# The v projection of a one-core transformer layer: three one-pass products in place of one float32 product

**Trace summary.** The page is one execution under the profiler, slowest core; times in us unless marked ns, Lnnn a source line. Parts: engine busy times, 40 slices in busy tenths (PEclk is TensorE's granted clock), DMA queues, the critical chain, the costliest instruction groups (busy, mean ns, idle before and its releaser), DMA issues.

```text
span 1987.4 us, 57849 instructions
## 1 busy us (share of the span) xinstructions
PE 1809.2 (91%) x21893; PEld 1238.4 (62%) x21893; DVE 1538.1 (77%) x3289; ACT 1047.6 (53%) x2081; POOL 904.8 (46%) x828
## 2 busy tenths in 40 slices
PE   2589999999999999999999999999999999999975
PEld 1356666666666666666666666666666666666644
DVE  3668787778888778888887888887788887878743
ACT  1246555555654555655555565555556555555633
POOL 4324454354544345454444545543454554444322
PEclk9689999999999999999999999999999999999968
DMA  1331233332233333223333312333332233333220
GB/s 58 85 87 43 58 97 97 97 87 64 57 88 97 97 94 76 63 63 97 97 98 91 77 53 74 98 97 98 90 76 64 65 98 97 98 93 71 57 53 22
DMA packets 111473, 157.68 MB, mean 79 GB/s; under 512 B 9890, under 2 KB 61859, under 8 KB 111268
## 3 DMA queue, kind: packets, MB, share of 16 engines
q1 hardware_dynamic: 111268, 154.45, 31.1%
HBM read 35.40 MB, written 16.78 MB: 26 GB/s over the span
## 4 chain that ended last, share of the span: by engine, by line
PE 52%; DMA 15%; SPq 12%; DVE 11%; issue 4%; ACT 4%; POOL 1%; DVEq 0%; ACTq 0%; POOLq 0%
DMA k_st<-parts 14%; SPq L301 12%; PE bank_p L921 7%; PE bank_p L905 6%; PE bank_o L1005 5%; PE bank_s L963 5%; PE bank_o L963 5%; PE bank_s L979 5%; PE bank_s L955 4%; PE bank_o L955 4%; PE bank_s L985 4%; PE bank_t L898 3%; PE bank_t L1021 3%; DVE rms_v L656 2%; PE bank_p L894 2%
## 5 line engine op out<-in xcount | busy, mean ns | idle before, releaser
L564 ACT ACTIVATE prob<-bank_s 128x512 f32<-128x512 f32 x512 | 305.1, 596 | 127.5 <-PE bank_s L985 124.3
L409 POOL TENSOR_TENSOR parts<-rest,parts 128x512 bf16<-128x512 f32 x128 | 150.3, 1174 | 396.5 <-ACT parts L506 396.5
L445 ACT ACTIVATE v_own<-bank_p 128x256 f32<-128x256 f32 x128 | 48.4, 378 | 402.8 <-PE bank_p L905 402.8
L985 PEld LDWEIGHTS bank_s<-q_st,k_st 99*128 99x128 bf16 (+1 forms) x4096 | 188.5, 100 | 79.0 <-issue 26.1
L668 DVE TENSOR_REDUCE smax<-bank_o 128x4 f32<-128x512 f32 x256 | 172.0, 686 | 62.1 <-PE bank_o L963 61.8
L979 PE MATMUL bank_s<-mask_b,ident_b 128*128 128x512 bf16 x512 | 199.7, 390 | 8.8 <-DMA q_st<-neg_p 8.8
L985 PE MATMUL bank_s<-q_st,k_st 99*128 99x64 bf16 (+1 forms) x4096 | 207.3, 194 | 0.0
L668 DVE TENSOR_REDUCE smax<-bank_s 128x4 f32<-128x512 f32 x256 | 175.0, 688 | 33.5 <-PE bank_s L963 32.2
L399 POOL TENSOR_SCALAR x_in<-x_in,mv,rstd 128x256 f32<-128x256 f32 x128 | 169.8, 1336 | 5.8 <-POOL rstd L391 5.8
L955 PE MATMUL bank_s<-mask_a,ident_b 128*128 128x512 bf16 x256 | 105.6, 412 | 69.4 <-DMA k_st<-parts 69.4
L417 POOL TENSOR_TENSOR xT_lo<-xT,xT_hi 128x512 fp32r<-128x512 f32 x64 | 81.7, 1277 | 178.6 <-DVE xT_hi L745 178.6
(11 more groups left out here) (128 smaller groups left out, 4443.8 us busy)
## 6 DMA issues: line engine op xcount, KB each, us to landing
q_st<-parts SPq DMA_DIRECT2D x192, 256.0 KB, 5.3
k_st<-parts SPq DMA_DIRECT2D x192, 256.0 KB, 6.3
x_in<-x SPq DMA_DIRECT2D x32, 512.0 KB, 8.7
x<-x SPq DMA_DIRECT2D x32, 512.0 KB, 3.5
out<-x SPq DMA_DIRECT2D x32, 512.0 KB, 3.0
q_st<-neg_p SPq DMA_DIRECT2D x96, 16.0 KB, 2.1
xT<-wqkT SPq DMA_DIRECT2D x1, 512.0 KB
w_v<-wvT SPq DMA_DIRECT2D x1, 256.0 KB
```

The costliest lines, as they stand in the source:

```text
L564: nc.scalar.activation(prob[n % 3][:, :, :].rearrange("p h q -> p (h q)"), bank_s[n % 2][:, :], ACT.Exp).then_inc(prob_ready, 1)
L985: last = nc.tensor.matmul(dst[P - (hi - lo):P, WINDOW * j:WINDOW * j + WINDOW], k[0:ROWS, h, lo:hi], q[0:ROWS, h, WINDOW * i:hi], start=Fa ...
```

**Old kernel.**

| what | value |
| --- | --- |
| median of 3 runs | 1986.74 us (1979.76 to 1988.9) |
| profiled execution, its own time / span | 1989.42 us / 1987.4 us |
| granted TensorE clock, mean | 0.953 |
| TensorE products (PE) busy | 1809.2 us (91%) |
| weight loads (PEld) busy | 1238.4 us (62%) |
| VectorE (DVE) busy | 1538.1 us (77%) |
| ScalarE (ACT) busy | 1047.6 us (53%) |
| GpSimd (POOL) busy | 904.8 us (46%) |
| chain that ended last: PE / DMA / SPq / DVE | 52% / 15% / 12% / 11% |

**Reference program.**

```python
x = x + attn(layernorm(x));  x = x + ffn(layernorm(x))

def attn(x):                                   # x: 32 x 512 x 256, float32
    q = rmsnorm(proj(wq_w, wq_b), qn_w)        # proj(w, b) = x @ w.T + b, split into heads
    k = rmsnorm(proj(wk_w, wk_b), kn_w)
    v = proj(wv_w, wv_b)
    scores = where(allowed, q @ k.T * scale, -inf)   # window of 64, causal
    return softmax(scores) @ v @ wo_w.T + wo_b

def ffn(x):                                    # xr, xk: mixes of x and x shifted by a token
    return sigmoid(xr @ W_r.T) * (square(relu(xk @ W_k.T)) @ W_v.T)
```

**Modification.** The weight of v is loaded into the second half of `xr`, which is free at the start, and split there once into a high and a low part. Each token tile's v is then six one-pass products (two halves of the channels, three pairs of parts) of 256 columns, in place of two float32 products. VectorE now also waits for the v products before it overwrites the high part of x.

```diff
-        w_v = sb("w_v", [P, KT, D])
+        w_v_hi = sb("w_v_hi", [P, KT, D], FP32R)
+        w_v_lo = sb("w_v_lo", [P, KT, D], FP32R)
...
-        w_qk, w_k = xT, xr[:, :, 0:D]
+        w_qk, w_k, w_v = xT, xr[:, :, 0:D], xr[:, :, D:2 * D]
...
-            for w, w_hi, w_lo in ((w_qk, w_qk_hi, w_qk_lo), (w_k, w_k_hi, w_k_lo)):
+            for w, w_hi, w_lo in ((w_qk, w_qk_hi, w_qk_lo), (w_k, w_k_hi, w_k_lo), (w_v, w_v_hi, w_v_lo)):
                 const(nc.vector.tensor_copy(w_hi[:, :, :], w[:, :, :]))
                 const(nc.vector.tensor_tensor(w_lo[:, :, :], w[:, :, :], w_hi[:, :, :].bitcast(FP32),
                                               ALU.subtract))
...
                         dve.wait_ge(qk_done, count)
+                        dve.wait_ge(v_done, count)
                 nc.vector.tensor_copy(xT_hi[:, k, :], xT[:, k, :]).then_inc(xT_hi_ready, 1)
...
-                token_product(bank_p[1][:, 0:D], lambda k: xT[:, k, P * t:P * t + P], w_v, True, v_done)
+                for k in range(KT):
+                    for x_half, w_half in ((xT_hi, w_v_hi), (xT_hi, w_v_lo), (xT_lo, w_v_hi)):
+                        last = nc.tensor.matmul(
+                            bank_p[1][:, 0:D], x_half[:, k, P * t:P * t + P], w_half[:, k, :],
+                            start=(k == 0 and x_half is xT_hi and w_half is w_v_hi),
+                            stop=(k == KT - 1 and x_half is xT_lo))
+                last.then_inc(v_done, 1)
```

**Estimate beforehand.** The prediction took TensorE to bound the stretch where the change acts, with VectorE nearly as full. A gain of 6 us less about 1 us for the weight split gave 5 us, so 1982 us, range 1971 to 1994.

**Effect.** About level: a run takes 0.34% more time than it did.

The changed kernel takes 1993.82 us (median of 20 runs, 1989.47 to 1999.8); the kernel before, in as many runs, 1987.77 us. The ratio is 1.0034, 95% interval 1.0020 to 1.0047: slower, by about 7 us, where 5 us less had been forecast. The profiled execution took 1997.52 us (span 1995.7 us, granted clock 0.949).

What follows compares the result with a forecast made beforehand.

Steps and rivals of the forecast that it cites:

- The cost of a v tile, 0.87 us in the new form against 1.06 us: On TensorE's chain: six one-pass products at 0.13 to 0.17 us each, a tile at 0.76 to 1.0 us, likely 0.87.
- the prediction's way to a slower kernel: On TensorE: weight loads can't overlap, products take 190 ns or more, a tile over 1.14 us; 1999 us; over 0.5% slower: 0.15.
- What the first and the last token tile of a pass gain goes into waits: Tile 0 precedes the wait for the stacked k, tile 3 that for the maxima's rows; their gains go into those waits.
- One tile's gain a pass on the path, 0.19 us or 6 us in all: Between the maxima: tile 1's gain counts, tile 2's mostly ends in VectorE's backlog; 0.19 us times 32 is 6 us.
- The split of the weight at the start, 1 us: At the kernel's start, splitting v's weight into high and low parts adds about 1 us.

**Why the prediction was wrong.**

The main cause of the slowdown: TensorE now waits longer for the stacked k, which DMAs must deliver before a pass takes its first maxima: 2.5 us on average in place of 2.1. Behind that wait the chip grants it 1.2 GHz in more passes and for longer. Of the 29 passes in the middle of each trace, 23 had such a stretch before and 27 after; those in which it took up most of the first 8 us rose from 3 to 6. A pass with a low stretch took 58.6 us before against 57.1 us without. With small products filling the wait, the clock behind it stayed at 2.4 GHz in every one of these passes, and the kernel took 1947 us with the float32 product and 1945 us with the three one-pass products. As far as four runs of each resolve it, the loss is gone, and both are 2% faster.

- **The cost of a v tile, 0.87 us in the new form against 1.06 us: right.** The chain showed 0.90 us. The products follow each other every 0.12 us, so the prediction's way to a slower kernel, weight loads that pace the products at 0.19 us, did not come true. The kernel ended slower another way, which the prediction did not have.
- **What the first and the last token tile of a pass gain goes into waits, and that was taken as free: this is the step that failed.** The time does go into the wait for the stacked k, but that wait has a price. A longer one is followed by a low clock more often, and the half-speed stretch behind it lies on the path. With only the first tile in the new form, which could gain nothing elsewhere, the wait grew by 0.37 us, the clock was full in 2 passes of 29, and the kernel was slower by 0.38% (0.04% to 0.73%, so by itself this time is weak evidence), as much as with the whole change (0.34%). The sign was on the page before: a mean granted clock of 0.953. It was not asked where the missing 5% lay.
- **One tile's gain a pass on the path, 0.19 us or 6 us in all: too much; the runs show nothing of it.** With the clock held by filling the wait, the stretch from the first maxima to the second scores shrank from 25.69 to 25.41 us on average, about what two tiles gain; but the rest of the pass, up to the next stacked k, grew from 31.49 to 31.75 us. The whole pass stayed at 57.17 against 57.16 us. So even this gain was gone by the next stacked k. VectorE, which runs without a gap from the later maxima through the sums of squares to the normalised q and k, fits as the reason: the stacked loads start from its results. That was read from its timeline and not tried by a run that makes VectorE faster; nor were the two fillers quite alike, the changed kernel's being some 0.4 us longer.
- **The split of the weight at the start, 1 us: not visible** in the total, and not measured by itself.

How much of the loss is clock can be read in two ways. In the profiled executions, span times missing clock is 1987.4 x 0.047 = 93 us before and 1995.7 x 0.051 = 102 us after: 8 to 9 us more at most, the last digit of the clock being worth 2 us, and the spans differ by 8.3 us. And run by run the time follows the clock: the changed kernel took 1995.7 to 1999.8 us in its runs at 0.945 and 1989.5 to 1991.7 us at 0.950; the kernel before, in a later batch of runs, took 1992.7 us at 0.951 and 1979.1 us at 0.961. At 0.951 the changed kernel took 1991.3 us, much like the kernel before. That is a sign and no proof: on another chip the kernel before took 2000.9 to 2004.5 us at 0.951, so the clock alone does not fix the time across batches.

The Trainium skill, page "TensorE: Matmul & The Clock Gate", section "HAM oscillation — how this bites in real kernels", tells of a kernel whose products wait for a DMA in every turn of its loop and start each turn at the low clock, and reckons the penalty as half of the throttled time. This trace agrees in kind, in 23 of 29 passes before and 27 after; by half of the throttled time the difference would be the 8 to 9 us worked out above.

What stays open: why a few tenths of a microsecond more of waiting make the low stretches so much more frequent. That they do shows within the kernel before itself: 5 of its 8 passes with a wait of at most 1.92 us kept the full clock, and only one of the 21 with a wait of 1.97 us or more; in the changed kernel only one of 29 waits was so short. No run lengthened the wait with the products ahead of it left alone, so the length of the wait is not fully parted from the kind of product. What comes nearest is the changed kernel with the first tile alone back in float32: the products just ahead of the wait were then the old ones, the wait was 2.57 us on average against 2.24 us before, both with the long wait at the start counted in, and the clock was no better than with the full change. Its measured time was too uncertain to say more.

**What to carry to other kernels.**

Time saved on TensorE ahead of a wait isn't always free: look at the granted clock behind each wait before calling it slack, and ask whether a saving makes the wait longer. Here the clock was worth 40 us of 1990, and the whole change to v a few at most, none that the runs could show. Products that do nothing but fill a wait can be the better change, as long as they fit into the wait and their instructions don't upset the loop's fetches.

**What the runs showed of the hardware.**

- Waits of about 2 us of TensorE, once in a pass of some 58 us that is otherwise dense, were followed by stretches at 1.2 GHz: in 3 of the 8 passes with a wait of at most 1.92 us and in 20 of the 21 with a wait of 1.97 us or more.
- Filling 1.5 us of a wait of 2.2 us with seven products of 128x512 bf16 raised the mean granted clock from 0.953 to 0.982 and made the kernel 2.0 to 2.2% faster.
- A longer loop body on TensorE can cost more than its products: ten small products more in each pass brought a stall of 6.9 us at the back edge in 13 passes, 90 us in all, with 203 packets on the queue of instruction fetches in place of 190. Three larger products in the same place brought none, with 190 packets. The Trainium skill, page "Runtime: NRT & Kernel Launch", section "Instruction fetch mechanics", says that a taken branch to code outside what is held locally waits for a fetch of it; one more fetch for each stall agrees with that, though no run tried the cause by itself.
- Weight loads of 128x128 float32r, recorded with 187 ns each, let products of 256 columns follow each other every 0.12 us.
